# Radial matmuls between the output matmuls, a ring of three banks, earlier gathers and statistics, and clearing from ScalarE's queue, in the first edge stage of a four-layer graph network

### Which function is being tuned?

```python
# layer 0, per edge (s = 64 scalars, v = 32 vectors of 3)
x_src, x_dst = norm(node[src]), norm(node[dst])        # equivariant layer norm of gathered rows
m_s = x_src_s @ Ws_src + x_dst_s @ Ws_dst              # messages; the vectors alike
w = edge_attr_16 @ W_rbf                               # radial weights, 16 -> 224
m1_s, m1_v = _cg_tp(m_s, m_v, y0, y1, *w)              # products with the edge's attributes
a = leaky(m1_s @ W_alpha) * alpha_dot                  # summed per head
ex = exp(a - segment_max(a, dst)[dst]); alpha = ex / segment_sum(ex, dst)
val_s = m1_s @ Ws_val; val_v = (m1_v @ Wv_val) * sigmoid(val_s @ Wg)
m2_s, m2_v = _cg_tp(sigmoid(val_s), val_v, y0, y1, w2...)
h = [m2_s @ Ws_vlin, m2_v @ Wv_vlin]                   # second outputs
agg = segment_sum(alpha * h, dst)
x = layernorm(x + node + agg @ Wp)
# layers 1 to 3: lighter edge layers (one product, one segment sum), then a node update
```

### What does the change do?

The ring of the first edge stage gets three banks in place of two (12 steps a trip, two of its entries count double). The radial matmuls and their evacuations are split: chunk 0 goes ahead of the first half of the outputs, chunk 1 ahead of the second half, chunk 2 between the transposes of the normed rows and the messages. Gathers go out three trips ahead, the statistics and the power are made two trips ahead, and VectorE does the statistics between first_outputs and inputs. The table is cleared by 17 transfers on ScalarE's queue at the kernel's start, from node buffers that lie side by side, and SyncE loads the first indices ahead of the weights.

```diff
-RING_E = {0: 10, 1: 6, 2: 6, 3: 9}
+RING_E = {0: 12, 1: 6, 2: 6, 3: 9}
...
@@ sync: first loads ahead of the weights, no clearing
                 for g in range(2):
                     load_idx(Trip(0, g))
                     load_radial(Trip(0, g))
-                    load_attrs(Trip(0, g))
+                    load_y(Trip(0, g))
                 if l == 0:
-                    sp.wait_ge(w_load, N_LOAD)
-                    az = agg.rearrange("(p i) f -> p (i f)", p=128).rearrange("p (i k f) -> i p k f", k=4, f=784)
-                    for i in range(24):
-                        sp.dma_start(az[i], zeros[:, :, :].broadcast_to((128, 4, 784))).then_inc(z_store, 16)
+                    sp.wait_ge(w_zero, 1 + N_CLEAR)
+                    for dst, src in loads:
+                        sp.dma_start(dst, src, allow_slow_non_contiguous=True).then_inc(w_load, 16)
+                    sp.wait_ge(w_dve, GRAPH_STEPS)
+                    sp.dma_start(runs_d[:, :, :], runs[:, :, :]).then_inc(g_store, 16)
+                    sp.dma_start(scix_d[:, :], scix[:, :]).then_inc(g_store, 16)
+                    sp.wait_ge(g_store, 32)
+                for g in range(2):
+                    load_runs(Trip(0, g))
                 next_idx(Trip(0, 2))
...
@@ gpsimd
                 def edge_trip(tr):
-                    if l == 0 and tr.has(1, ETRIPS):
-                        inv_norms(tr.shift(1))
-                    if tr.has(ahead, ETRIPS):
-                        gathers(tr.shift(ahead))
+                    if tr.has(3, ETRIPS):
+                        gathers(tr.shift(3))
                     if tr.has(-1, ETRIPS):
                         scatters(tr.shift(-1))
+                    if l == 0 and tr.has(2, ETRIPS):
+                        inv_norms(tr.shift(2))
...
@@ scalar, at its start
+            ac.dma_start(hrow_i[:, :], ...).then_inc(g_load, 16)
+            ac.wait_ge(w_zero, N_CLEAR + 2)
+            az = agg.rearrange("(p i) f -> p (i f)", p=128)
+            for i in range(Z_DMAS):
+                lo, hi = i * Z_PER * AW, min((i + 1) * Z_PER, Z_ROWS) * AW
+                ac.dma_start(az[:, lo:hi], AGall[:, 0:hi - lo]).then_inc(z_store, 16)
...
@@ scalar, first_trip
+                    if tr.has(-1, ETRIPS) and tr.has(1, ETRIPS):
+                        wait(ac, S["prod_done"], cnt(ph, "prod_done", tr.shift(-1), nc_))
                     for h in range(2):
+                        if tr.has(1, ETRIPS):
+                            radial_chunk(tr.shift(1), h)
                         ac.wait_ge(S["ob_full"], ob_val(ph, tr, f"o{h}"))
...
                     if tr.has(1, ETRIPS):
-                        norm_and_messages(tr.shift(1))
-                        radial_out(tr.shift(1))
+                        norm_t(tr.shift(1))
+                        radial_chunk(tr.shift(1), 2)
+                    if tr.has(2, ETRIPS):
+                        squares(tr.shift(2))
+                    if tr.has(1, ETRIPS):
+                        messages_out(tr.shift(1))
...
                     inputs_t(tr)
-                    if tr.has(2, ETRIPS):
-                        squares(tr.shift(2))
...
@@ tensor, outputs and first_trip
                     for j in range(T):
                         if j % (2 * per_bank) == 0:
                             if l == 0:
+                                if tr.has(1, ETRIPS):
+                                    radial_chunk(tr.shift(1), j // 2)
+                                if j == 0 and tr.has(1, ETRIPS):
+                                    pe.wait_ge(S["prod_done"], cnt(ph, "prod_done", tr, nc_))
                                 ob_free(ob_val(ph, tr, f"o{j // 2}"))
...
                     outputs(tr)
                     if tr.has(1, ETRIPS):
-                        norm_and_messages(tr.shift(1))
-                        radial_out(tr.shift(1))
+                        norm_t(tr.shift(1))
+                        radial_chunk(tr.shift(1), 2)
+                        messages_in(tr.shift(1))
                     pe.wait_ge(S["e2_done"], cnt(ph, "e2_done", tr))
                     inputs_t(tr, E2, "t")
...
@@ vector
+                    norm_stats(Trip(0, 1))
                     inputs(Trip(0, 0))
                     def edge_trip(tr):
-                        if tr.has(1, ETRIPS):
-                            norm_stats(tr.shift(1))
                         products(tr)
                         if tr.has(1, ETRIPS):
                             norm_rows(tr.shift(1))
                         if tr.has(-1, ETRIPS):
                             attention(tr.shift(-1))
                         first_outputs(tr)
+                        if tr.has(2, ETRIPS):
+                            norm_stats(tr.shift(2))
                         if tr.has(1, ETRIPS):
                             inputs(tr.shift(1))
```

More of the change, by code:

```diff
@@ L244, in ring_step @@
     if l == 0:
-        lead = 7
+        lead = 8
         if what[0] == "t":
-            return 0, lead + (0 if tr.g == ETRIPS - 1 else 7) + k
+            return 0, lead + (1 if tr.g == ETRIPS - 1 else 9) + k
         if tr.g == 0:
-            return None, {"n": 0, "e": 3, "w": 4}[what[0]] + k
-        return -1, lead + {"e": 0, "n": 1, "w": 4}[what[0]] + k
+            return None, {"n": 0, "e": 4, "w": 5}[what[0]] + k
+        return -1, lead + {"e": 1, "w0": 2, "w1": 3, "n0": 4, "n1": 5, "n2": 6, "w2": 7}[what]
     eh = 3 if l == 3 else 2
@@ L284, in ring_inc @@
 def ring_inc(l, what):
-    return 2 if l == 3 and what == "h" else 1
+    return 2 if (l, what) in ((3, "h"), (0, "e"), (0, "t0")) else 1
 def ob_val(ph, tr, what):
@@ L338, in gnn_kernel @@
         ones_k = sb("ones_k", [EP, EP])
-        zeros = sb("zeros", [128, 1, 784])
         dst_i = sb("dst_i", [EP, ET], i32)
@@ L439, in gnn_kernel @@
         X = [sb(f"X{q}", [NP, T, XW]) for q in range(NBUF)]
-        AG = [sb(f"AG{q}", [NP, T, AW]) for q in range(NBUF)]
+        AGall = sb("AG", [NP, NBUF * T * AW])
+        AG = [AGall[:, q * T * AW:(q + 1) * T * AW].rearrange("p (t f) -> p t f", t=T) for q in range(NBUF)]
         XA = [sb(f"XA{q}", [NP, T]) for q in range(NBUF)]
@@ L602, in gnn_kernel @@
         N_CLEAR = len(cleared)
+        Z_ROWS, Z_PER = AROWS // 128, NBUF * T
+        Z_DMAS = -(-Z_ROWS // Z_PER)
         N_LOAD = 16 * len(loads)
@@ L619, in _ @@
             sp.dma_start(dst_i[:, :], A["dst"].rearrange("(p t) -> p t", t=ET)).then_inc(g_load, 16)
-            sp.dma_start(hrow_i[:, :], A["dst"].rearrange("(a p t) -> t a p", a=1, t=ET)[0]
-                         .broadcast_to((EP, EP)), allow_slow_non_contiguous=True).then_inc(g_load, 16)
             dcol = A["dst"].rearrange("(p t) -> p t", t=ET)
@@ L630, in _ @@
                          allow_slow_non_contiguous=True).then_inc(g_load, 16)
[L632 to L639, removed]
             for l in range(4):
@@ L662, in load_radial, with load_y, load_runs, load_attrs @@
                     sp.dma_start(es_in[tr.b][:, 0:T * rad], es_v[tr.lin(1, 0)]).then_inc(S2["ldr"][tr.b], 16)
-                def load_attrs(tr):
+                def load_y(tr):
                     q = tr.q
                     sp.dma_start(y_in[q][:, :, :], y_v[tr.lin(1, 0)]).then_inc(S4["ldy"][q], 16)
+                def load_runs(tr):
+                    q = tr.q
                     sp.dma_start(kc[q][:, :, :], k_v[tr.lin(1, 0)]).then_inc(S4["ldy"][q], 16)
+                def load_attrs(tr):
+                    load_y(tr)
+                    load_runs(tr)
                 for g in range(2):
@@ L768, in _ @@
                 gp.memset(t[:, :], 0.0).then_inc(w_zero, 1)
-            gp.memset(zeros[:, :, :], 0.0).then_inc(w_zero, 1)
+            gp.memset(AGall[:, :], 0.0).then_inc(w_zero, 1)
             gp.memset(ident[:, :], 0.0).then_inc(w_zero, 1)
@@ L815, in scatters @@
                     if tr.g == 0 and l == 0:
-                        gp.wait_ge(z_store, 16 * 24)
+                        gp.wait_ge(z_store, 16 * Z_DMAS)
                         gp.sem_inc(go, 1)
@@ L833, in inv_norms @@
                     c.end()
-                ahead = 3 if l else 2
-                for g in range(ahead):
-                    gathers(Trip(0, g))
+                gathers(Trip(0, 0))
+                gathers(Trip(0, 1))
                 if l == 0:
                     inv_norms(Trip(0, 0))
+                gathers(Trip(0, 2))
+                if l == 0:
+                    inv_norms(Trip(0, 1))
                 def edge_trip(tr):
-                    if l == 0 and tr.has(1, ETRIPS):
-                        inv_norms(tr.shift(1))
-                    if tr.has(ahead, ETRIPS):
-                        gathers(tr.shift(ahead))
+                    if tr.has(3, ETRIPS):
+                        gathers(tr.shift(3))
                     if tr.has(-1, ETRIPS):
                         scatters(tr.shift(-1))
+                    if l == 0 and tr.has(2, ETRIPS):
+                        inv_norms(tr.shift(2))
```

(47 more changed lines are left out.)

### What does the profiler show before the change?

The page is one execution under the profiler, slowest core; times in us unless marked ns, Lnnn a source line. Parts: engine busy times, 40 slices in busy tenths (PEclk is TensorE's granted clock), DMA queues, the critical chain, the costliest instruction groups (busy, mean ns, idle before and its releaser), DMA issues.

```text
span 5526.8 us, 96494 instructions
## 1 busy us (share of the span) xinstructions
PE 4073.6 (74%) x19471; PEld 3025.4 (55%) x19471; DVE 3974.2 (72%) x14143; ACT 2295.1 (42%) x4753; POOL 3492.9 (63%) x4409
## 2 busy tenths in 40 slices
PE   1588888888866668777666667877666699997887
PEld 1466666666645554454455545544466455555665
DVE  2588888888869994444588865545688766665998
ACT  0233333333325553333244443333355544443777
POOL 2477777777734447888644458888556678785444
PEclk9787787778778787888766668888776699998999
DMA  5411111111118872222356542222477522223776
GB/s 172 154 35 35 37 35 35 35 36 36 35 40 227 235 217 56 53 53 53 87 178 182 174 131 53 55 54 55 144 210 213 167 58 62 61 62 101 235 235 206
DMA packets 760876, 594.36 MB, mean 108 GB/s; under 512 B 307759, under 2 KB 643135, under 8 KB 760720
## 3 DMA queue, kind: packets, MB, share of 16 engines
q1 hardware_dynamic: 603152, 449.29, 28.2%
q0 software_dynamic: 157568, 143.55, 11.0%
HBM read 361.87 MB, written 245.17 MB: 110 GB/s over the span
## 4 chain that ended last, share of the span: by engine, by line
DVE 34%; PE 20%; issue 17%; POOL 13%; DMA 7%; ACT 4%; SPq 3%; DVEq 1%; POOLq 1%; ACTq 0%
POOL agg L820 6%; PE ps L1143 5%; DVE nbs L1876 5%; PE ps L1227 3%; DVE AGN L1823 3%; DMA agg<-OUT,scid 3%; PE ps L1253 3%; DVE R L1852 3%; PE ps L1315 2%; POOL G L790 2%; DVE nmv L1883 2%; DMA es_in<-in_edge_attr 2%; DVE R L1864 2%; PE ps L1257 2%; SPq L678 2%
## 5 line engine op out<-in xcount | busy, mean ns | idle before, releaser
L820 POOL DMA_INDIRECT agg<-OUT,scid x800 | 1039.6, 1300 | 322.9 <-issue 254.2
L1533 DVE TENSOR_TENSOR PR<-ps,WT 128x500 f32<-128x500 f32 (+1 forms) x500 | 329.7, 676 | 709.3 <-PE ps L1315 688.9
L1372 PE MATMUL ps<-nwm,WT 128*128 128x128 f32 (+1 forms) x3136 | 590.8, 346 | 186.2 <-DVE R L1852 185.5
L1372 PEld LDWEIGHTS ps<-nwm,WT 128*128 128x128 f32 x3136 | 524.4, 243 | 277.9 <-DVE R L1852 233.0
L1253 PE MATMUL ps<-rb,PR 128*125 128x193 f32 (+2 forms) x1600 | 543.2, 427 | 96.4 <-ACT O L1014 43.0
L790 POOL DMA_INDIRECT G<-tab_a,gidx x400 | 519.6, 1299 | 135.8 <-issue 125.8
L790 POOL DMA_INDIRECT Y<-in_x,gidx x300 | 415.5, 1385 | 208.4 <-issue 208.4
L874 POOL TENSOR_TENSOR nrs<-nrs,mhalf 128x4 f32<-128x4 f32 x392 | 411.5, 1050 | 71.9 <-POOL nrs L873 71.9
L1143 PE MATMUL ps<-ident,es_in 125*16 125x125 f32 (+2 forms) x800 | 153.5, 328 | 346.5 <-DMA es_in<-in_edge_attr 341.8
L1876 DVE BATCH_NORM_STATS2 nbs<-R 128x6 f32<-128x160 f32 x1568 | 394.0, 314 | 13.5
L950 ACT ACTIVATE WT<-ps 128x500 f32<-128x500 f32 (+1 forms) x500 | 293.3, 587 | 251.8 <-PE ps L1227 251.8
(11 more groups left out here) (255 smaller groups left out, 10100.2 us busy)
## 6 DMA issues: line engine op xcount, KB each, us to landing
X<-tab_a SPq DMA_DIRECT2D x196, 322.0 KB, 3.7
agg<-zeros SPq DMA_DIRECT2D x24, 1568.0 KB, 19.1
AG<-agg SPq DMA_DIRECT2D x98, 384.0 KB, 3.1
tab_a<-Y SPq DMA_DIRECT2D x100, 322.0 KB, 4.3
AG<-agg SPq DMA_DIRECT2D x98, 328.0 KB, 4.5
AG<-agg SPq DMA_DIRECT2D x98, 324.0 KB, 3.8
AG<-agg SPq DMA_DIRECT2D x98, 322.0 KB, 3.5
X<-tab_b SPq DMA_DIRECT2D x98, 322.0 KB, 4.2
```

The costliest lines, as they stand in the source:

```text
L820: gp.indirect_dma_start(agg[:, :], bass.IndirectOffsetOnAxis(ap=scid[b][:, j:j + 1], axis=0), OUT[b][:, j, :], None, bounds_check=AROWS - ...
L1372: pe.matmul(NPO[b][:, j // 2, o + 32:o + w], NT[b][:, j * NP:(j + 1) * NP], nwm[l][:, :], start=l < 3, stop=True, skip_group_check=l == 3)
```

### How fast was the old version?

| what | value |
|---|---|
| time, median of 3 runs | 5534.59 us (5534.29 to 5542.61) |
| profiled execution, its own time / its span | 5528.55 us / 5526.8 us |
| busy over the span: PE / DVE / ACT / POOL | 74% / 72% / 42% / 63% |
| busy from 800 to 1200 us: PE / DVE / ACT / POOL | 334.3 / 343.2 / 141.9 / 290.1 us |
| granted clock from 800 to 1200 us | 0.80 |
| DMA from 120 to 180 us | 401 GB/s |

### What happened to the run time?

Slower: a run takes 1.5% more time than it did.

The changed kernel takes 5623.3 us (median of 4 runs, 5618.15 to 5626.48) against 5535.0 us of the kernel before on the same chip: ratio 1.0151, 95% interval [1.0137, 1.0165]. It is 88.3 us slower.

The account below looks back on a forecast made before the run. The prediction took a trip-to-trip loop through VectorE, TensorE and ScalarE, not one full engine, to bound the first edge stage. 5534.6 + 90 (trips) - 45 (start) = 5580 us, within 5455 to 5645.

Parts of the forecast that it names:

- 28.5 + 2.7 = 31.2 us, less 0.4: 30.8 us a trip: First edge stage: statistics join VectorE's trip-to-trip loop, less a clock allowance; 1.8 us more a trip, +90 us over 50 trips.
- The waits that the change takes away only free slack: First edge stage: removing the power wait, TensorE's gaps and two-bank stalls only makes VectorE wait for the second outputs instead.
- 0.4 us for a clock granted a little sooner: First edge stage loop: allowance for an earlier granted clock, taking a trip from 31.2 to 30.8 us.
- The start gets 45 us shorter: Kernel start: clearing on ScalarE's queue begins near 20 us, so the loop reaches full pace some 45 us sooner.
- The strongest way to the other side: TensorE's high clock holds through transposes and second outputs, cutting 2.8 us: 28.4 us a trip, about 5460 us; faster 0.36.

### Why the prediction had the right side and half the size

**The main cause.** The change made the kernel 88 us slower (5623.3 us against 5535.0) because it put VectorE's statistics (2.7 us a trip) between first_outputs and inputs. There they lie on the loop that sets the trip: the transposed inputs EE, TensorE's transposes and second outputs, ScalarE's copy, attention, first_outputs, inputs, the next EE. Before the change they ran inside the 9 us or so in which VectorE would have to wait for the second outputs anyway. With this one step moved behind inputs, and all else of the change kept, the kernel took 5523.7 us in place of 5623.3, and the trip fell from 30.90 us to 28.76, against 28.75 before the change. With the 8 bn_stats of the statistics done twice at the new place (1.02 us), the trip grew by 1.27 us.

**"28.5 + 2.7 = 31.2 us, less 0.4: 30.8 us a trip."** The loop as read before the change, with the statistics added and 0.4 us taken off for the clock. Right in its mechanism, a little small as a difference: over the 49 trips the trip grew by 2.15 us (28.75 to 30.90) where 1.8 was forecast, over the stage by 105 us where 90 was. The last trips have less to do and pull these means down; between 400 and 1550 us the trip went from 28.9 to 31.2 us. So the 29.0 us taken for the trip of before was right, and the trip came out as the sum without the 0.4. That the sum is met to 0.1 us is in part luck: the part of the loop from first_outputs to the next EE grew by 3.1 us and not by 2.7, and the part from the copied second outputs to first_outputs shrank by 0.6 us.

**"The waits that the change takes away only free slack."** Right in the main. The wait for GpSimd's power, 1.57 us a trip, vanished, and VectorE waits 1.6 us for the transposes of EE and 1.9 us for the second outputs instead. The 0.6 us are what came of it: before, VectorE was in part of the trips itself late for the copied second outputs, and now it always waits for them. Three banks, radial matmuls in TensorE's gaps and gathers three trips ahead brought the trip nothing on balance: with the statistics alone moved back it was 28.76 us, against 28.75 before. In that kernel VectorE also stood for about 4 us once in four trips, with no other engine to wait for, against 2 us before the change; so a small gain may be hidden there. The radial matmuls between the outputs cost something by themselves: put back in one piece behind the messages, the kernel took 5604.4 us (30.61 us a trip), and VectorE waited 0.75 us a trip for the first outputs in place of 1.04.

**"0.4 us for a clock granted a little sooner."** This term did not come. From EE to the copied second outputs a trip took 8.7 us on average between 400 and 1550 us, against 8.9 before. TensorE had been late for EE by 2.0 to 3.0 us in a third of the trips, and is not any more; but the granted clock in its first 3.6 us at EE fell from 0.68 to 0.52 on average. It finishes its messages early, stands idle for 3.8 to 4.3 us ahead of EE, and comes to it at the low of its two clocks. With the radial matmuls in one piece behind the messages, one trip came to EE after 0.33 us with the clock at 0.84 and the next after 2.21 us with 0.50. The Trainium skill, "TensorE: Matmul & The Clock Gate", part 1, says that the gate goes by how busy the array has recently been, with half rate as the resting state; by that rule, the trace agrees in these two trips. Gaps of 0.8 to 1.5 us with the statistics moved back also met 0.50 to 0.61, so the gap alone does not foretell the clock, and no run here isolates it.

**"The start gets 45 us shorter."** This step failed: the first attention came 16.4 us earlier, and moving the clearing back to SyncE's queue, all else kept, cost only 4.7 us of it. The prediction took the clearing for the obstacle and the queue it is issued from for the cure. The clearing did move, from the stretch of 78 to 184 us to that of 11 to 124 us, but the small transfers that carry the weights now run beside it, and every engine needs them. SyncE issued one in about 0.6 us before and in mostly 1.2 to 1.5 us beside the clearing, the last of them landed at 125.6 us, and TensorE's first instruction started at 125.7 us, not at 69.1. The old order had used that time: with the clearing back on SyncE's queue TensorE starts at 54.3 us and the first trip's products are made at 86 us, during the clearing; then, with the next indices behind the clearing in the same queue, TensorE has no work from about 102 us until 172 us. Either way some 39 MB have to be written at about 400 GB/s, and the loop reaches its pace behind them. The Trainium skill, "DMA: Bandwidth & Descriptors", section "Issuing engines are not separate DMA queues", says that transfers started by ScalarE, SyncE or GpSimd all run on the same 16 engines and interleave. By that rule the trace agrees: from 60 to 120 us the DMA engines were busy all the time, at 426 GB/s.

**The strongest way to the other side** was the high clock held through the second outputs. It did not come (0.52 on average in the first 3.6 us at EE): the gaps that the radial matmuls filled lie in the middle of TensorE's work, and their time came back as one longer gap ahead of EE. What it would be worth can be read from the two trips just named: 7.3 us from EE to the copied second outputs at the higher clock, 9.6 us at the lower, 2.3 us where 2.8 was forecast.

Both errors lie on the same side: the trips cost 15 us more than forecast and the start gave 29 us less. Together that is the difference between the +45 us forecast and the +88 us measured.

### What carries over to other kernels?

In an engine that runs its work in program order, a step that depends on nothing recent is free only inside a wait. Before moving it further ahead, walk the loop from one trip's value to the next and see on which side of the wait it lands; to run it earlier is no gain if that is the stretch where the engine is never idle. Shares of busy time and gaps on another engine do not tell this; adding a known dose at the place, or moving the step alone, does.

The clearing took 93 to 113 us for its 39 MB whichever queue issued it; what changed was which small loads ran beside it or stood behind it. Ask that before moving such a transfer.

### What did the runs show of the hardware?

- VectorE stands still once in a pass of its loop of four trips, with no other engine to wait for: 1.9 to 2.2 us before the change, about 0.9 us that can be seen after it (VectorE waits for TensorE at that place anyway), and 3.1 to 3.4 us and then about 1 us more when the statistics stand behind inputs. It always meets the first steps of the pass. The Trainium skill, "Runtime: NRT & Kernel Launch", section "Instruction fetch mechanics", says that a taken branch whose target is outside the fetched pages stalls for a fetch. The traces agree with that in time: in each of these stands between 380 and 1600 us, before the change, after it and with the statistics behind inputs, a transfer of 8 KB on the queue that the profile calls instruction starts 1.7 to 2.2 us before VectorE goes on (there are some six such transfers in a pass). With the statistics behind inputs, from 735.6 to 738.8 us (queue: packets, MB, share of 16 engines):

```profile
q14 instruction: 1, 0.01, 0.6%
```

No run took the branch away, so the cause is likely and not shown.

- Small weight loads took about twice as long to issue beside the clearing stream (about 0.6 us against mostly 1.2 to 1.5 us), and SyncE's last one landed 28 us after the queue had issued it.
